# Group 0 of a graph layer takes its window counts as constants, and the head of the kernel is reordered

**Profile.** How to read it: one execution, slowest core, us unless ns; L and a number is a source line. 1 busy time by engine, 2 the same in 40 slices (tenths; PEclk the granted TensorE clock), 3 DMA queues, 4 the chain that set the end, 5 groups by cost and what they waited for, 6 DMA issues and landing times.

```text
span 2562.0 us, 52429 instructions
## 1 busy us (share of the span) xinstructions
PE 2496.2 (97%) x11802; PEld 2062.1 (80%) x11803; DVE 1446.1 (56%) x2976; ACT 1549.7 (60%) x2649; POOL 581.0 (23%) x998
## 2 busy tenths in 40 slices
PE   4799999999999999999999999999999999999997
PEld 3688888888888888888888888888888888888886
DVE  5466565565555555555555555555555555555554
ACT  2356566565666665666666666666666666666664
POOL 4333222222222221211212212112112122121121
PEclk8899999999999999999999999999999999999999
DMA  5544554545454544444454454444444444444441
GB/s 146 191 151 153 161 166 148 182 141 187 140 176 143 165 152 171 139 155 157 141 170 143 147 174 139 151 163 136 165 147 147 169 141 149 172 136 156 158 144 65
DMA packets 187562, 393.00 MB, mean 153 GB/s; under 512 B 54392, under 2 KB 54392, under 8 KB 174496
## 3 DMA queue, kind: packets, MB, share of 16 engines
q1 hardware_dynamic: 111888, 209.23, 25.2%
q10 hardware_dynamic: 51568, 102.41, 10.5%
q0 software_dynamic: 23600, 77.12, 10.3%
HBM read 286.53 MB, written 102.86 MB: 152 GB/s over the span
## 4 chain that ended last, share of the span: by engine, by line
PE 96%; DMA 1%; issue 1%; DVE 1%; SPq 0%; DVEq 0%; ACT 0%; POOL 0%; POOLq 0%; ACTq 0%
PE ps_g L807 85%; PE ps_hT L807 11%; DMA side_more_gath<-in_x,side_more_rec 0%; DMA side_more_rec<-by_dst 0%; DVEq L239 0%; DMA following<-in_edges 0%; PE ps_g L787 0%; DVE side_more_lo L683 0%; PE ps_g L798 0%; PE ps_g L792 0%; SPq L335 0%; SPq L239 0%; SPq L330 0%; ACT side_more_hi L461 0%; DVE side_more_local L676 0%
## 5 line engine op out<-in xcount | busy, mean ns | idle before, releaser
L807 PE MATMUL ps_g<-hT_hi,w_hi 128*128 128x512 f32 x1568 | 620.3, 396 | 1.4 <-DVE hT_lo L697 1.4
L807 PE MATMUL ps_g<-w_hi,hid_hi 128*128 128x512 f32 x1564 | 621.0, 397 | 0.0
L807 PE MATMUL ps_g<-hT_hi,w_lo 128*128 128x512 f32 x1568 | 620.6, 396 | 0.0
L807 PE MATMUL ps_g<-hT_lo,w_hi 128*128 128x512 f32 x1568 | 619.7, 395 | 0.0
L807 PE MATMUL ps_g<-w_hi,hid_lo 128*128 128x512 f32 x1564 | 618.0, 395 | 0.0
L807 PE MATMUL ps_g<-w_lo,hid_hi 128*128 128x512 f32 x1564 | 615.4, 394 | 0.0
L490 ACT ACTIVATE hid_hi<-ps_g,b_col 128x512 fp32r<-128x512 f32 x392 | 270.0, 689 | 500.0 <-PE ps_g L807 499.9
L703 DVE TENSOR_TENSOR hid_lo<-ps_g,hid_hi 128x512 fp32r<-128x512 f32 x392 | 269.3, 688 | 498.3 <-ACT ps_g L491 498.3
L713 DVE SCALAR_TENSOR_TENSOR rows<-ps_g,rows 128x512 f32 (+1 forms) x391 | 270.4, 692 | 317.0 <-PE ps_g L807 210.7
L480 ACT CAST hT_hi<-ps_hT 128x512 fp32r<-128x512 f32 x392 | 211.2, 594 | 386.5 <-PE ps_hT L807 386.5
L419 POOL TENSOR_TENSOR inv_std<-var_eps,minus_half 128x4 f32<-128x4 f32 x98 | 102.0, 1041 | 1329.2 <-DVE var_eps L732 1329.2
(11 more groups left out here) (74 smaller groups left out, 2111.9 us busy)
## 6 DMA issues: line engine op xcount, KB each, us to landing
xT_in<-in_xT SPq DMA_DIRECT2D x98, 1024.0 KB, 5.1
rows<-in_x SPq DMA_DIRECT2D x97, 1024.0 KB, 6.4
out<-rows ACTq DMA_DIRECT2D x97, 1024.0 KB, 5.2
side_base_rec<-by_dst SPq DMA_DIRECT2D x196, 1.0 KB, 1.7
side_base_gath<-in_x,side_base_rec POOLq DMA_INDIRECT x196, 3.6
rows<-in_W SPq DMA_DIRECT2D x2, 1024.0 KB, 8.5
side_more_rec<-by_dst SPq DMA_DIRECT2D x99, 1.0 KB, 2.9
side_more_gath<-in_x,side_more_rec POOLq DMA_INDIRECT x99, 3.6
```

The lines of the kernel that those rows point to most:

```text
L807: return nc.tensor.matmul(out_, a, b, start=start, stop=stop, skip_group_check=True)
```

**Timings so far.**

| | before |
|---|---|
| device time, median of 3 (lowest to highest) | 2565.38 us (2564.94 to 2566.78) |
| profiled execution, its device time | 2563.78 us |
| profiled execution, span in the trace | 2562.0 us |
| TensorE matmul busy | 2496.2 us (97%) |
| ScalarE busy | 1549.7 us (60%) |
| VectorE busy | 1446.1 us (56%) |
| GpSimd busy | 581.0 us (23%) |
| mean DMA traffic | 153 GB/s |
| chain of waits, share of TensorE | 96% |

**Task.**

```python
agg = jax.ops.segment_sum(x[src], dst, num_segments=50000)
h = x + agg
h = jax.nn.relu(h @ W1 + b1)
h = jax.nn.relu(h @ W2 + b2)
out = layernorm(x + h)            # over the 512 values, eps 1e-5
```

**Modification.** For group 0 `uses_so_far` gives the constant 0 instead of a read of the table. The number of turns through the four buffers is computed straight from the counts of one group, into a new row `n_turns`; `table_ready` reaches 2 when `n_further` and `n_turns` are there, and 3 when the table of sums is there, which is now waited for after group 0's work. On GpSimd the base gathers of group 0 stand ahead of any wait for the counts. The priming matmuls come before the table's matmuls, which use other PSUM banks now; the low half of the weights is computed on VectorE before the table is read back, and the read-back stands between the first windows of side 0 and those of side 1. The second group's transposed rows are loaded ahead of the first group's rows.

```diff
@@ -120,6 +120,7 @@
         n_gran = sb("n_gran", [1, UNITS * P], I32)
         further = sb("further", [1, UNITS * P], I32)
         n_further = sb("n_further", [1, UNITS * P], I32)
+        n_turns = sb("n_turns", [1, UNITS * P], I32)
         uses_col = sb("uses_col", [P, MORE * UNITS])
         uses_row = sb("uses_row", [1, MORE * UNITS * P], I32)
 
@@ -236,6 +237,8 @@
 
         def uses_so_far(eng, i, s, g):
 
+            if isinstance(g, int) and g == 0:
+                return 0
             return eng.value_load(uses_row[0:1, bass.ds(g + (i * UNITS + s) * P, 1)], min_val=0, max_val=1 << 20)
 
         def if_unsorted(eng):
@@ -259,7 +262,7 @@
 
             with eng.If(n[s] > MORE):
                 used = [uses_so_far(eng, i, s, g) for i in range(MORE)]
-                turns = uses_so_far(eng, 0, s, g + 1) - used[0]
+                turns = eng.value_load(n_turns[0:1, bass.ds(g + s * P, 1)], min_val=0, max_val=1 << 20)
                 with eng.Fori(1, turns) as turn:
                     for i in range(MORE):
                         if i == 0:
@@ -350,9 +353,12 @@
             load_xT(0)
             sp.wait_ge(table_ready, 1)
             load_windows(0)
+            load_xT(1)
+            sp.wait_ge(table_ready, 3)
             load_x(0, FULL, False)
             for g in range(1, RING):
-                load_xT(g)
+                if g > 1:
+                    load_xT(g)
                 load_windows(g)
                 load_x(g, FULL, False)
             with sp.Fori(RING, groups - 1) as g:
@@ -392,7 +398,6 @@
                     column(a * GRAN, 0, first=a == 0)
                     with pool.Fori(1, GRAN) as r:
                         column(r + a * GRAN, r, first=False)
-            pool.wait_ge(table_ready, 2)
             last_row = pool.to_reg(N - 1)
 
             def gather(w, use, window=0):
@@ -425,9 +430,15 @@
                 nc.gpsimd.tensor_scalar(shift[0:r, 0:n], t, -1.0, 0.0, ALU.mult, ALU.add).then_inc(norm_ready, 1)
 
             def gather_group(g, factors=True):
+                early = isinstance(g, int) and g == 0
+                if early:
+                    for s in range(UNITS):
+                        gather(sides[s].base, g)
+                    pool.wait_ge(table_ready, 2)
                 n = further_windows(pool, g)
                 for s in range(UNITS):
-                    gather(sides[s].base, g)
+                    if not early:
+                        gather(sides[s].base, g)
                 for s in range(UNITS):
                     first_further(pool, s, g, n, gather)
                 if factors:
@@ -436,6 +447,7 @@
                     rest_further(pool, s, g, n, gather)
 
             gather_group(0, factors=False)
+            pool.wait_ge(table_ready, 3)
             gather_group(1, factors=False)
             gather_group(2)
             with pool.Fori(3, groups) as g:
@@ -566,6 +578,7 @@
             rest_further(act, 1, 0, n, split_hi)
             drain_hT(1, 0)
             seed_hT(0, 1)
+            act.wait_ge(table_ready, 3)
             for_groups(act, body)
             normalise(groups - 1, LAST, range(TILES))
             store(groups - 1, LAST)
@@ -595,7 +608,7 @@
             dve.wait_ge(falls_step, 1)
             nc.vector.tensor_reduce(n_falls[:, :], falls[:, :, :], AX.XY, ALU.add).then_inc(falls_step, 1)
             dve.wait_ge(falls_summed, 1)
-            nc.vector.tensor_copy(unsorted[:, :], ps_hT[0][0:1, 0:1]).then_inc(order_known, 1)
+            nc.vector.tensor_copy(unsorted[:, :], ps_g1[1][0:1, 0:1]).then_inc(order_known, 1)
 
             with if_unsorted(dve):
 
@@ -648,25 +661,31 @@
                                                 start_row[0:1, :], ALU.add, ALU.subtract))
             step(nc.vector.tensor_scalar(further[:, :], n_gran[:, :], float(PER_WINDOW), float(-PER_WINDOW),
                                          ALU.max, ALU.add))
+            nc.vector.tensor_scalar(n_further[:, :], further[:, :], ROUND_SHIFT, None, ALU.arith_shift_right)
             for i in range(MORE):
                 last = nc.vector.tensor_scalar(uses[:, i * U:(i + 1) * U], further[:, :],
                                                float(PER_WINDOW * (MORE - 1 - i)), None, ALU.add)
             step(last)
+            nc.vector.tensor_scalar(n_turns[:, :], uses[:, 0:U], ROUND_SHIFT + MORE_SHIFT, None,
+                                    ALU.arith_shift_right).then_inc(table_ready, 1)
+            dve.wait_ge(table_ready, 2)
             step(nc.vector.tensor_scalar(uses[:, :], uses[:, :], ROUND_SHIFT + MORE_SHIFT, None,
                                          ALU.arith_shift_right))
             nc.vector.tensor_copy(uses_f[:, :], uses[:, :]).then_inc(counted, 1)
-            nc.vector.tensor_scalar(n_further[:, :], further[:, :], ROUND_SHIFT, None, ALU.arith_shift_right)
-            dve.wait_ge(turned, 1)
-            nc.vector.tensor_copy(uses_col[:, :], ps_g2[0][:, 0:MORE * UNITS]).then_inc(turned_read, 1)
-            dve.wait_ge(rowed, 1)
-            for i in range(2):
-                last = nc.vector.tensor_copy(uses_row[0:1, i * D:(i + 1) * D], ps_g2[1 + i][0:1, :])
-            last.then_inc(table_ready, 1)
 
             dve.wait_ge(w_hi_ready, 2)
             for i in range(2):
                 last = nc.vector.tensor_tensor(w_lo[:, i], w_raw[:, i], w_hi[:, i].bitcast(F32), ALU.subtract)
             last.then_inc(w_ready, 1)
+
+            dve.wait_ge(turned, 1)
+            nc.vector.tensor_copy(uses_col[:, :], ps_g1[1][:, 0:MORE * UNITS]).then_inc(turned_read, 1)
+
+            def read_sums():
+                dve.wait_ge(rowed, 1)
+                for i in range(2):
+                    last = nc.vector.tensor_copy(uses_row[0:1, i * D:(i + 1) * D], ps_g1[1 + i][0:1, :])
+                last.then_inc(table_ready, 1)
 
             def place(s, g):
 
@@ -765,6 +784,7 @@
             dve.wait_ge(zeroed, 2 + (1 + MORE) * UNITS)
             n = further_windows(dve, 0)
             first_windows(0, 0, n)
+            read_sums()
             first_windows(1, 0, n)
             rest_further(dve, 0, 0, n, place(0, 0))
             drain_hT(0, 0)
@@ -780,27 +800,26 @@
                     pe.sem_inc(w.agg_done, 1)
             pe.wait_ge(zeroed, 2)
             pe.wait_ge(falls_step, 2)
-            nc.tensor.matmul(ps_hT[0][0:1, 0:1], n_falls[:, :], ones[:, 0:1], start=True,
+            nc.tensor.matmul(ps_g1[1][0:1, 0:1], n_falls[:, :], ones[:, 0:1], start=True,
                              stop=True).then_inc(falls_summed, 1)
             for a in range(GC):
                 pe.wait_ge(behind_ready, 2 * a + 2)
                 last = nc.tensor.matmul(ps_g1[0][:, :], ones_r[:, :], behind[a], start=a == 0, stop=a == GC - 1)
             last.then_inc(behind_summed, 1)
 
+            for bank in ps_hT + ps_g2:
+                nc.tensor.matmul(bank[:, :], ones_r[:, :], behind[0], start=True, stop=True).then_inc(primed, 1)
             pe.wait_ge(counted, 1)
             for i in range(MORE * UNITS):
-                last = nc.tensor.matmul(ps_g2[0][:, i:i + 1], uses_f[0:1, i * P:(i + 1) * P], ones[0:1, 0:1],
+                last = nc.tensor.matmul(ps_g1[1][:, i:i + 1], uses_f[0:1, i * P:(i + 1) * P], ones[0:1, 0:1],
                                         start=True, stop=True)
             last.then_inc(turned, 1)
             pe.wait_ge(turned_read, 1)
             for i in range(MORE * UNITS):
                 at = i * P % D
-                last = nc.tensor.matmul(ps_g2[1 + i * P // D][0:1, at:at + P], uses_col[:, i:i + 1], before,
+                last = nc.tensor.matmul(ps_g1[1 + i * P // D][0:1, at:at + P], uses_col[:, i:i + 1], before,
                                         start=True, stop=True)
             last.then_inc(rowed, 1)
-            pe.wait_ge(table_ready, 2)
-            for bank in ps_hT + ps_g2:
-                nc.tensor.matmul(bank[:, :], ones_r[:, :], behind[0], start=True, stop=True).then_inc(primed, 1)
             pe.wait_ge(w_ready, 1)
 
             def matmul(out_, a, b, start, stop):
@@ -878,9 +897,11 @@
                     aggregate(1, g + 1, n)
                 second_product(g, shape, 3)
 
+            pe.wait_ge(table_ready, 2)
             n = further_windows(pe, 0)
             aggregate(0, 0, n)
             aggregate(1, 0, n)
+            pe.wait_ge(table_ready, 3)
             for_groups(pe, body)
 
 
```

**Estimate beforehand.** The body was taken as bound by TensorE, the head as a chain of latencies. Head terms 9 + 1.6 + 1.9 - 1.3, about 11 us less, gave 2554.5 us, range 2550 to 2559.

**Outcome.** Run time went down by 0.64%.

| | before | after |
|---|---|---|
| device time, median of 4 (lowest to highest) | 2565.93 us (2564.94 to 2566.78) | 2549.15 us (2548.59 to 2549.71) |
| span of the profiled execution | 2562.0 us | 2546.8 us |
| start of the first product | 88.59 us | 73.48 us |
| from there to the end of the span | 2473.41 us | 2473.32 us |
| TensorE matmul busy | 2496.2 us | 2495.7 us |

The ratio is 0.9936, with a 95% interval of 0.9924 to 0.9948: 16.8 us faster, between 13.3 and 19.5 us.

What follows compares the result with a forecast made beforehand.

Steps and rivals of the forecast that it cites:

- That nothing behind the first product changes, and the whole gain of the head reaches the end: TensorE-bound body, busy 2348 of 2362 us from 200 us on, stays unchanged; all of about 11 us reaches the end.
- The slower outcome that was also weighed: First products at a lower TensorE clock, later loads swallowing the gain: 11 us lost again plus some 8, 2573 us; slower 0.03.
- The earlier start, put at 9 us: In the head, further record loads start about 9.5 us earlier and group 0's gathers 8 to 9 us; 9 us summed.
- The reads of the table that group 0 no longer makes: Group 0's windows: SyncE saves six reads of 0.27 us, 1.6 us; VectorE saves 1.9 us, one of five pairs staying.
- The read-back of the table, now inside group 0's windows: VectorE reads the table back within group 0's windows, costing 1.3 us against the gains.
- That priming and the low half of the weights fit in front: In the head, ScalarE's seeds, primed earlier, and VectorE's low half of the weights fit ahead of the earlier gathers.
- The first gather taken as 3.34 us long by itself: In the head, the first base gather takes 3.34 us, so gathers were put only 8 to 9 us forward.

Runs made afterwards that it cites:

- the constants alone: The kernel before with group 0's count as the constant 0 as the only edit, every engine still waiting for the table: 2556.06 us, ratio 0.9967.

**Why the prediction had the direction right and the gain too small.**

The kernel became faster for two reasons. Group 0's edges are worked 8.7 us earlier, since nothing of them waits for the table of sums any more; and no engine reads that table for group 0, which gave up to 7.7 us more. A read-back of the table that now stands among group 0's windows took 1.3 us of it. The forecast was 2554.5 us, from 11 us less in the head; the medians moved by 16.8 us and the traces by 15.2 us. Step by step:

- **That nothing behind the first product changes, and the whole gain of the head reaches the end.** Right: from the first product on the traces took 2473.41 us before and 2473.32 us after. The slower outcome that was also weighed, through a lower clock of TensorE, did not come: from 200 us on the granted clock is 1.00 in both traces. The 8 us that the forecast put on it came from no row.
- **The earlier start, put at 9 us.** Right within half a microsecond: the first aggregating matmul, which adds the first gathered rows, went from 39.00 to 30.33 us, 8.67 us. As a change by itself it is worth less. With all the reads put back from a row of zeros, so that only the wait for the table was gone, the first aggregating matmul was as early, but the first product only 6.4 us earlier than before (82.22 instead of 88.59 us): two record loads on its chain took 2.4 us longer to land than the same two before.
- **The reads of the table that group 0 no longer makes, put at 1.6 us on SyncE and 1.9 us on VectorE.** This is the step that failed, and it makes most of the miss: 3.5 us were forecast and 7.7 us came, 5.5 ahead of the read-out of side 0's sums from PSUM and 2.25 behind it, in side 1. With them 8.7 + 7.7 - 1.3 gives the 15.1 us that the traces show, against 9 + 3.5 - 1.3. With the constant 0 as the only edit to the kernel before, while every engine still waited for the table, the first product came 9.2 us earlier and the kernel took 2556.06 instead of 2565.55 us; 2.4 of the 9.2 us belong to TensorE's clock in that run, which leaves 6.8 us for the reads alone. Whether the other 0.9 us of the 7.7 are theirs, or come from record loads that landed sooner or later (1.7 to 3.4 us on the chains of these three kernels), was not tried.
- **Why the reads were under-priced.** On SyncE the forecast took the one piece of 0.27 us for the read. The period of the record loads was the right measure, since it holds all that hangs on a read: it fell from 1.86 to 1.23 us, 0.6 us for each. With the reads put back on SyncE alone, the first product came 3.7 us later. On VectorE the five pairs of 0.30 and 0.18 us were taken as 0.48 us each, but they began 0.61 us apart (50.90, 51.51, 52.13 us). And reads on TensorE were left out of the sum altogether, though the chain of waits of the kernel before showed pauses of 0.90 and 1.40 us under "issue"; they went with the constant 0 as the only edit, and with every engine's reads put back they were there again, 0.88 and 0.97 us. What the reads on GpSimd, ScalarE and VectorE cost by themselves was not measured.
- **The read-back of the table, now inside group 0's windows, put at 1.3 us.** Right: 1.27 us, on the chain.
- **That priming and the low half of the weights fit in front.** Right for the end, and a small gain of its own: with the old order put back, the first product was 2.0 us later (75.51 us) and the kernel took 2550.88 us.
- **The first gather taken as 3.34 us long by itself.** Wrong, without harm to the sum: with the old order, a first gather with no work on VectorE beside it took 1.26 us. See the last section.

The medians moved by more than the spans because the traced execution of the kernel before, 2563.78 us, was 2.2 us under its median and that of the kernel after, 2548.61 us, 0.5 us under its own; nothing is built on the difference.

**What to carry to other kernels.**

Price a value that a sequencer reads from memory by the period of the work that it paces, not by its piece on the chain of waits: here 0.27 us on the chain was 0.6 us per load, and on TensorE the reads stood only as "issue". Where such a value is a constant for the first turn of a loop, peeling that turn takes away both the reads and the wait for whatever computes them: here 6.8 us with only the reads gone, the clock aside, 6.4 us with the wait gone and the new order in place, and 15.1 us with all of it. In a head that is a chain of latencies, moving a start by 8.7 us moves the end by as much only if nothing further down the chain grows; with the wait gone and the reads kept, loads behind it landed later, and 6.4 us were left.

**What the runs showed of the hardware.**

An indirect gather that GpSimd issued while VectorE computed the low half of the weights, a subtraction of two tensors in the local memory, ended 0.9 to 1.2 us after that work did, whenever it had begun, in all six kernels. In the kernel after, the work ended at 22.35 us (17.88 + 4.47) and the gather at 23.49 (19.41 + 4.08), 1.14 us behind; with the constants alone at 30.62 and 31.77 us, 1.15 behind; with the old order at 31.10 and 31.99 us, 0.9 behind, and there it was the sixth gather, 5.15 us long, while the first, with nothing beside it, took 1.26 us. So the length belongs to the overlap and not to being the first. The Trainium skill, page "SBUF — State Buffer", section "Who interferes with whom", says that "A DVE instruction with two SBUF inputs contends with a GpSimd instruction that reads SBUF"; the trace agrees if the gather, which takes its row numbers from a record tile in the local memory, counts as such an instruction: gathers took 3.34 to 5.15 us beside that subtraction against 1.0 to 1.5 us for the others of group 0. The same section tells of a probe in which `tensor_tensor`, the operation of this subtraction, did not stall a DMA; here the gathers beside it took longer, and the measurement decides. That it is this rule which holds the gather was not tried by taking the subtraction away.

TensorE's granted clock mattered even in so short a stretch, and it did not follow from when the work began: side 1's matmuls began at 70.92 us with all reads put back and at 71.04 us with the constants alone, and the mean clock over them was 0.80 and 1.00. Busy time by stretch over the last 16 matmuls of side 0 and the 56 of side 1 (columns as above), in the kernel after:

```profile
57.50:61.05 3.55, 3.50 (x16) 3.21 (x16) 0.00 (x0) 0.00 (x0) 0.75 (x1) 0.56 0.94 331
63.60:72.20 8.60, 8.44 (x56) 8.24 (x56) 2.16 (x5) 1.32 (x3) 5.29 (x5) 0.80 0.41 98
```

and with the constants alone:

```profile
65.70:68.50 2.80, 2.37 (x16) 2.02 (x16) 0.00 (x0) 0.04 (x1) 0.81 (x1) 1.00 1.05 407
71.00:78.00 7.00, 6.92 (x56) 6.71 (x56) 2.07 (x5) 1.25 (x3) 3.32 (x4) 1.00 0.42 110
```

The 56 matmuls are busy 8.44 us at a mean granted clock of 0.80 and 6.92 us at 1.00, with 2.62 us of idle TensorE ahead of them in both. The mean of 0.80 is a mix of two levels: from 65.49 to 67.20 us the granted clock was 0.50, which is 1.2 GHz, and four matmuls took 1.05 us; from 70.02 to 72.20 us it was 1.00, which is 2.4 GHz, and four took 0.64. So 1.5 us of the earlier start were lost here, and 0.9 us in side 0's last 16 matmuls. That is the 2.4 us that are missing: from the constants alone to the kernel after, the first aggregating matmul moved by 8.3 us and the first product by 5.9. What made the clock differ was not tried.

The DMA queue that carries instructions moved 494 packets (4.05 MB) in the kernel before and in the two with reads put back, and 34 packets (0.28 MB) in the three whose SyncE makes no such reads. No cost of it shows behind the head, where the traces before and after took the same time within 0.1 us. Why the count changes was not tried.
